# Another layout of the projection tasks over the steps of a strip in a block-local attention kernel

**Trace summary.** How to read it: one execution, slowest core, us unless ns; L and a number is a source line. 1 busy time by engine, 2 the same in 40 slices (tenths; PEclk the granted TensorE clock), 3 DMA queues, 4 the chain that set the end, 5 groups by cost and what they waited for, 6 DMA issues and landing times.

```text
span 6640.7 us, 312242 instructions
## 1 busy us (share of the span) xinstructions
PE 5200.5 (78%) x134837; PEld 3948.4 (59%) x134837; DVE 3580.2 (54%) x6371; ACT 2252.0 (34%) x4702; POOL 1805.8 (27%) x1704
## 2 busy tenths in 40 slices
PE   0078888888878888788888888788888888888887
PEld 0056666666666666666666666666666666666665
DVE  5645555555545555555555555555555555455554
ACT  0023333333333333333333333333333333333333
POOL 2212232222222223223232222222232232323232
PEclk9989999898989898888989998898999899898988
DMA  7644444434444444444444444444444443434444
GB/s 266 254 128 127 127 134 132 133 120 134 127 137 123 126 131 134 135 123 137 123 140 120 132 132 126 140 121 138 122 131 136 129 135 120 146 116 136 124 131 129
DMA packets 406404, 905.67 MB, mean 136 GB/s; under 512 B 54197, under 2 KB 262399, under 8 KB 404735
## 3 DMA queue, kind: packets, MB, share of 16 engines
q1 hardware_dynamic: 359103, 652.71, 32.0%
q0 software_dynamic: 45888, 232.32, 11.2%
HBM read 564.44 MB, written 320.41 MB: 133 GB/s over the span
## 4 chain that ended last, share of the span: by engine, by line
PE 44%; DMA 33%; issue 8%; DVE 6%; SPq 5%; ACT 2%; POOL 1%; DVEq 0%; ACTq 0%; POOLq 0%
PE pvb L629 10%; DMA qs<-q_mem 6%; PE proj L521 6%; PE stb L606 6%; PE mxb L594 6%; DMA q_mem<-qnat 5%; DMA k_mem<-knat 5%; DMA b_mem<-qnat 5%; PE proj L551 5%; PE stb L611 5%; DMA bl<-b_mem 4%; PE proj L533 4%; PE proj L503 4%; DMA s_mem<-nmt 3%; DVE vt L826 3%
## 5 line engine op out<-in xcount | busy, mean ns | idle before, releaser
L769 ACT ACTIVATE prob<-stb 128x512 f32<-128x512 f32 (+1 forms) x2496 | 1288.7, 562 | 1699.3 <-PE stb L611 1697.3
L914 DVE TENSOR_REDUCE nm<-mxb 128x2 f32<-128x392 f32 x2320 | 1202.0, 560 | 883.0 <-PE mxb L594 882.1
L459 POOL TENSOR_TENSOR ostage<-osc,ostage 128x256 f32<-128x256 f32 x576 | 421.5, 732 | 3779.3 <-DVE osc L924 3777.2
L629 PE MATMUL pvb<-prob,vt 128*32 128x64 f32 (+1 forms) x27648 | 1156.3, 254 | 92.7 <-issue 90.5
L629 PE MATMUL pvb<-prob,ones 128*32 128x64 f32 (+1 forms) x27648 | 1128.5, 250 | 67.9 <-issue 67.7
L606 PE MATMUL stb<-bl,bhot 66*64 66x512 f16 (+1 forms) x4992 | 998.7, 399 | 232.0 <-DMA bl<-s_mem 206.1
L920 DVE RECIPROCAL rr<-pvb 128x256 f32<-128x256 f32 x576 | 1008.7, 1751 | 211.0 <-PE pvb L629 210.8
L611 PEld LDWEIGHTS stb<-qs,ks 128*64 128x64 f16 x19968 | 871.1, 116 | 313.7 <-issue 118.0
L611 PE MATMUL stb<-qs,ks 128*64 128x128 f16 (+1 forms) x19968 | 988.0, 223 | 74.4 <-issue 74.4
L594 PE MATMUL mxb<-ks,qs 128*64 128x128 f16 x18560 | 765.1, 227 | 253.3 <-DMA bl<-b_mem 217.1
L629 PEld LDWEIGHTS pvb<-prob,vt 128*32 128x32 f32 x27648 | 708.7, 116 | 395.8 <-issue 393.1
(11 more groups left out here) (68 smaller groups left out, 3969.6 us busy)
## 6 DMA issues: line engine op xcount, KB each, us to landing
ks<-k_mem SPq DMA_DIRECT2D x588, 208.0 KB, 3.6
qs<-q_mem SPq DMA_DIRECT2D x582, 192.0 KB, 4.0
k_mem<-knat SPq DMA_DIRECT2D x196, 416.0 KB
ostage<-in_x POOLq DMA_DIRECT2D x98, 768.0 KB, 5.7
q_mem<-qnat SPq DMA_DIRECT2D x194, 384.0 KB
b_mem<-qnat SPq DMA_DIRECT2D x194, 384.0 KB
out_x<-ostage POOLq DMA_DIRECT2D x96, 768.0 KB, 5.3
qs<-in_x SPq DMA_DIRECT2D x64, 768.0 KB, 7.0
```

Of the source, the lines that this page charges most:

```text
L459: nc.gpsimd.tensor_tensor(here, osc[:, w % 2], here, ALU.add).then_inc(res_done, 1)
L629: mm = nc.tensor.matmul(o, v, prob[:, g, h].rearrange("p r q -> p (r q)")[:, c0:c0 + n], start=(blk == m and m % 2 == 0 and g == 0 and kin ...
L769: nc.scalar.activation(prob[:, g, :, r0:r0 + n, :], stb[g][:].rearrange("p (h r q) -> p h r q", h=GH, r=2)[:, :, r0:r0 + n, :], ACT.Exp).t ...
L914: nc.vector.tensor_reduce(nm[:, m // 6, 2 * s:2 * s + 2, m % 6], windows, axis=AX.XY, op=ALU.max, negate=True).then_inc(max_done, 1)
```

**Timings so far.**

| | before |
|---|---|
| time, median of 3 runs | 6677.8 us (6644.59 to 6688.07) |
| profiled execution, its time | 6642.24 us |
| profiled execution, its span | 6640.7 us |
| TensorE matmuls busy | 5200.5 us (78%) |
| VectorE busy | 3580.2 us (54%) |
| ScalarE busy | 2252.0 us (34%) |
| GpSimd busy | 1805.8 us (27%) |
| mean granted TensorE clock | 0.906 of full speed |
| DMA queues | 905.67 MB, mean 136 GB/s |

**Reference program.**

```python
q = einsum('bchw,oc->bohw', gn(x), q_weight)             # 8 x 8 blocks
k, v = split(unfold(einsum('bchw,oc->bohw', gn(x), kv_weight), 14, halo=3))
attn = einsum('bnqd,bnkd->bnqk', q, k) * SCALE
attn = attn + pos_embed_rel(q, height_rel, width_rel)    # rel. logits of q
attn = softmax(attn, axis=-1)
out = x + fold(einsum('bnqk,bnkd->bnqd', attn, v))
```

**Patch.** The tasks of a strip are laid out anew over its steps. All four query tasks now belong to the strip two ahead and stand in steps 7 to 11; before, two of them stood in steps 0 and 1 of the strip before their use. The four logit tasks stand one in a step, in steps 1 to 4, and stood in pairs in steps 2 and 3. The key tasks move from steps 6, 7, 9 and 10 to 0, 3, 5 and 6. SyncE's list is put in the order of the new tasks, and both query loads are issued together at the start of a strip. The maxima of a strip start nine blocks ahead, and steps 8 and 9 have two of them, the second behind the tasks.

```diff
-    steps[0] = [("Q", 1, 1, 0)]
-    steps[1] = [("Q", 1, 1, 1)]
-    steps[2] = [("B", 1, 0, 0), ("B", 1, 0, 1)]
-    steps[3] = [("B", 1, 1, 0), ("B", 1, 1, 1)]
-    steps[4] = [("N", 0, 1), ("V", 1, 0)] + ([("W", 1, 0)] if t == NB - 1 else [])
-    steps[5] = [("V", 0, 3)] + ([("W", 0, 3)] if t == 0 else [])
-    steps[6] = [("K", 2, 0, 0)]
-    steps[7] = [("K", 2, 0, 1)]
-    steps[8] = [("V", 1, 1)] + ([("W", 1, 1)] if t == NB - 1 else []) + ([("Z", 0)] if t == NB - 2 else [])
-    steps[9] = [("K", 2, 1, 0)]
-    steps[10] = [("K", 2, 1, 1)]
-    steps[11] = [("N", 1, 0), ("Q", 2, 0, 0)]
-    steps[12] = [("V", 1, 2)] + ([("W", 1, 2)] if t == NB - 1 else []) + [("Q", 2, 0, 1)] \
-        + ([("Z", 1)] if t == NB - 2 else [])
+    top, edge = t == 0, t == NB - 2
+    low = t == NB - 1
+    steps[0] = [("V", 0, 3)] + ([("W", 0, 3)] if top else []) + [("K", 2, 0, 0)]
+    steps[1] = [("B", 1, 0, 0)]
+    steps[2] = [("B", 1, 0, 1)]
+    steps[3] = [("N", 0, 1), ("K", 2, 0, 1), ("B", 1, 1, 0)]
+    steps[4] = [("V", 1, 0)] + ([("W", 1, 0)] if low else []) + [("B", 1, 1, 1)]
+    steps[5] = [("K", 2, 1, 0)]
+    steps[6] = [("K", 2, 1, 1)]
+    steps[7] = [("Q", 2, 0, 0)]
+    steps[8] = [("V", 1, 1)] + ([("W", 1, 1)] if low else []) + ([("Z", 0)] if edge else [])
+    steps[9] = [("Q", 2, 0, 1)]
+    steps[10] = [("N", 1, 0), ("Q", 2, 1, 0)]
+    steps[11] = [("Q", 2, 1, 1)]
+    steps[12] = [("V", 1, 2)] + ([("W", 1, 2)] if low else []) + ([("Z", 1)] if edge else [])
...
-LEAD = 5
-
-
-def max_of(s):
-    if s < NB - 8:
-        return 0, s + 8
-    return (1, s - LEAD) if s >= LEAD else None
+AHEAD = 9
+MAXIMA = {0: [(0, 9)], 1: [(0, 10)], 2: [(0, 11)], 6: [(1, 0)], 7: [(1, 1)], 8: [(1, 2), (1, 3)], 9: [(1, 4), (1, 5)],
+          10: [(1, 6)], 11: [(1, 7)], 12: [(1, 8)]}
...
-                    store_q(0, p0 + at(t - 1, ("Q", 2, 0, 1)), n + 16)
                     sp.wait_ge(st_done, s0 + (t * STEPS + 1))
                     sp.sem_inc(passed_sp, 1)
                     load_q(nxt, 0)
-                    store_q(1, p0 + at(t, ("Q", 1, 1, 1)), n + 32)
                     load_q(nxt, 1)
-                    move_b(nxt, 0, p0 + at(t, ("B", 1, 0, 1)), n + 48)
-                    move_b(nxt, 1, p0 + at(t, ("B", 1, 1, 1)), n + 64)
-                    move_shift(now, 1, p0 + at(t, ("N", 0, 1)), n + 96)
-                    move_k((t + 2) % NB, 0, p0 + at(t, ("K", 2, 0, 1)), n + 112)
+                    move_b(nxt, 0, p0 + at(t, ("B", 1, 0, 1)), n + 16)
+                    move_shift(now, 1, p0 + at(t, ("N", 0, 1)), n + 48)
+                    move_k((t + 2) % NB, 0, p0 + at(t, ("K", 2, 0, 1)), n + 64)
+                    move_b(nxt, 1, p0 + at(t, ("B", 1, 1, 1)), n + 80)
+                    move_k((t + 2) % NB, 1, p0 + at(t, ("K", 2, 1, 1)), n + 96)
                     if t == NB - 2:
-                        move_z(0, p0 + at(t, ("Z", 0)), n + 128)
+                        move_z(0, p0 + at(t, ("Z", 0)), n + 112)
                         n = n + 16
-                    move_k((t + 2) % NB, 1, p0 + at(t, ("K", 2, 1, 1)), n + 128)
-                    move_shift(nxt, 0, p0 + at(t, ("N", 1, 0)), n + 160)
+                    store_q(0, p0 + at(t, ("Q", 2, 0, 1)), n + 112)
+                    move_shift(nxt, 0, p0 + at(t, ("N", 1, 0)), n + 144)
+                    store_q(1, p0 + at(t, ("Q", 2, 1, 1)), n + 160)
...
-                        block_of = max_of(s)
-                        if block_of is not None:
-                            ahead, m = block_of
-                            if ahead and m == 0:
-                                for g in range(GROUPS):
-                                    pe.wait_ge(moved_q[g], q0 + (t + 2) * MQ)
-                                    pe.wait_ge(moved_b[g], b0 + (t + 2) * MB)
-                                    pe.wait_ge(moved_k[g], k0 + (t + 2) * MK)
-                                if t == NB - 1:
-                                    pe.wait_ge(moved_z, z0 + 4 * MZ)
-                            maxima((t + ahead) % NB, m, m0 + (24 * t + 24 * ahead + 2 * m))
+                        for k, (ahead, m) in enumerate(MAXIMA.get(s, [])):
+                            if k == 0:
+                                if ahead and m == 0:
+                                    for g in range(GROUPS):
+                                        pe.wait_ge(moved_b[g], b0 + (t + 2) * MB)
+                                        pe.wait_ge(moved_k[g], k0 + (t + 2) * MK)
+                                    if t == NB - 1:
+                                        pe.wait_ge(moved_z, z0 + 4 * MZ)
+                                maxima((t + ahead) % NB, m, m0 + (24 * t + 24 * ahead + 2 * m))
                         for item in PLANS[t][s]:
                             task(t, item, p0 + at(t, item), at(t, item),
...
+                        for k, (ahead, m) in enumerate(MAXIMA.get(s, [])):
+                            if k == 1:
+                                maxima((t + ahead) % NB, m, m0 + (24 * t + 24 * ahead + 2 * m))
```

More of the change, by code:

```diff
@@ L324, in _ @@
             move_shift(0, 0, PROAT["N", 0, 0], 192)
+            store_q(0, PROAT["Q", 1, 0, 1], 208)
+            store_q(1, PROAT["Q", 1, 1, 1], 224)
             with sp.Fori(0, IMGS) as b:
@@ L328, in _ @@
                 s0 = sp.snap(b * (NB * STEPS))
-                n0 = sp.snap(b * (16 * (10 * NB + 2)) + 192)
+                n0 = sp.snap(b * (16 * (10 * NB + 2)) + 224)
                 for t in range(NB):
@@ L641, in _ @@
                     pe.wait_ge(moved_z, 2 * MZ)
-                    for m in range(8):
+                    for m in range(AHEAD):
                         maxima(0, m, 2 * m)
```

**Forecast.** TensorE together with SyncE's serial move queue was taken as the bound; per strip -0.6 - 2.1 - 2 + 3 = about -1.7, with fewer half-clock stretches about -2 us, times 96 about -190, so 6480 us, 8 in 10 between 6270 and 6720.

**Effect.** New time over old: 1.0276, so slower.

The change made the kernel slower: 6835.58 us (median of 4 runs, 6808.01 to 6871.91) against 6661.19 us for the kernel before (median of 4 runs, 6628.81 to 6688.07). The ratio is 1.0276, with a 95% interval of 1.0231 to 1.0321, and the forecast was 6480 us.

What follows compares the result with a forecast made beforehand.

Steps and rivals of the forecast that it cites:

- the wait for their loads: TensorE's wait for q_mem: query tiles stored in the strip before should shrink it from 2.1 to perhaps 1.5 us a strip.
- the wait of the scores for the moved shift: TensorE's wait for s_mem: the shift goes out before the last query store, so its 2.1 us a strip should go.
- the stalls of TensorE's sequencer: Sequencer holding up the weighing, 1.7 us a strip: spreading small matmuls should remove half the sequencer's stalls, about 2 us.
- the queue of moves: Four SyncE moves, steps 2 to 6: about 20 us against TensorE's 14 to 15; wait grows from 2.1 to about 5.
- The store waits in it: Mean store waits of SyncE's four successive moves, taken as 3.8, 1.7, 2.3 and 3.8 us within the about 20 us.
- fewer half-clock stretches: TensorE's half clock behind waits: fewer such stretches take the strip's sum from about -1.7 to about -2 us.
- a way to the slow side: Crowded stores hold step 6 over 8 us; ScalarE, awaiting the key move, holds exponentials: about 6800 us; slower given 0.19.

**Why the prediction was wrong.**

The main cause of the loss: the new layout puts four moves through DRAM one behind the other on SyncE (first group's logits, shift, first keys, second group's logits), and TensorE wants the last of them at step 6 of 13, for the first maxima of the next strip (raw scores that need the moved logits). That wait of TensorE rose from 2.1 to 7.5 us a strip, by 5.4 us in each of 96 strips or about 520 us, more than the change saves. With the first maxima a step later and nothing else changed, the kernel took 6461 us and was 2.4% faster than the kernel before (ratio 0.9756, interval 0.9714 to 0.9798).

- Right: queries stored a strip earlier shrink the wait for their loads. 2.1 to 1.5 us was forecast, and 2.1 to 1.5 us was measured.
- Right: the wait of the scores for the moved shift goes. It was 2.1 us a strip and does not show any more.
- Wrong in size: one logit task in a step was to halve the stalls of TensorE's sequencer (idle time with nothing in the profile that it waits for), by 2 us a strip. They fell from 4.7 to 3.8 us, by 0.9. The one row of stalls that the prediction worked from is 1.7 us a strip, of which half is 0.85; 2 us is about half of all the stalls. With the logit tasks in pairs in the new layout, and the moves in the order that goes with it, they were 4.6 us, so spreading seems to be what brings it, but it brings less.
- Wrong in size, and the step that failed: the queue of moves was named, with its mechanism, but put at about 20 us against 14 to 15 us of TensorE's work, a wait of about 5 us. The wait measured 7.5 us. From the end of the first group's logits on TensorE to the last landing 24.4 us passed on average over 31 strips, and TensorE had 17.2 us in between, 15 of matmuls as forecast and the rest stalls. So the length of the queue was the term that was too small. The store waits in it were good (11.6 us forecast, 12.4 measured). The sum lacked the way from TensorE through ScalarE and VectorE to the first store, 1.4 us, and left about 8.4 us for issuing and the last landing, where 10.6 us were spent: 6.1 on SyncE's issues, 2.7 from the last issue to its landing, and the rest between SyncE's instructions.
- Wrong: fewer half-clock stretches were to give 0.3 us more. The one long wait takes that back: behind a wait of 6.9 us the granted clock was 0.50 for the next 5.5 us, and the mean clock stayed at 0.906.

By the measured terms a strip changes by -0.6 - 2.1 - 0.9 + 5.4 + 0.3 (a new short wait of the maxima for VectorE) = +2.1 us, about 200 us for 96 strips; the spans differ by 229.6 us and the medians by 174 us. The forecast had -2 us a strip. The prediction also named a way to the slow side, with crowded stores, a wait of over 8 us at step 6 and a ScalarE that holds the exponentials until the keys are moved. Its time, 6800 us, came near, but its reasons are only half of it, so the nearness is in part luck: a store's wait was hardly longer than before (4.0 us against 3.8 for the logits), and the held ScalarE was not what ended the wait. Moving the second group's keys a step later, which set ScalarE free, made the kernel slower (ratio 1.0455) and left the wait at 7.6 us.

The order of the queue is no way out either. With the second group's logits moved ahead of the keys, their wait halved to 3.8 us, a wait of 4.0 us for the exponentials took its place, and the time rose to a ratio of 1.0472. What helped was to hide one store's round trip (both stores in flight at once: 0.9943) or to give TensorE more work ahead of the wait (0.9756).

Still open is a part of why delaying both the maxima and the second keys gave 0.9965 and not less than 0.9756. The wait for the logits grew there from 1.5 to 4.2 us while the one for the exponentials fell from 2.5 to 0.2 us; the stalls grew by 0.8 us and TensorE's matmul time by 0.5 us, at a lower granted clock (0.926 against 0.936). Why the stalls and the clock changed is not shown.

**What to carry to other kernels.**

When a layout puts store-and-reload moves close together on one in-order queue, add up the whole chain from the producer's last instruction to the last landing (hand-over, issuing, store round trips, landing) and set it against the work that the consumer has in between. If the chain is longer, move the consumer back or put two stores in flight; swapping the order here only changed who waited. Work taken from in front of such a wait and put behind it does not make the wait end earlier, so freeing one engine there can make the kernel slower: with 0.9 us of matmuls less in front of it, the strip grew by 0.9 us.

**What was not expected of the hardware.**

TensorE stops, for up to 5.6 us at a time, in the middle of a group of small matmuls, with nothing in the profile's rows that it waits for. These stalls cost 4.7 us a strip before the change, 3.8 us with one logit task in a step and 4.6 us with pairs. In the kernel before, one of 5.60 us lay in a stretch in which the DMA engines were busy for 0.85 of the time. The DMA packets of the trace point to a cause. One of their queues brings instructions, in packets of 16 KB. Between 2000 and 4080 us the kernel before has 60 of these stalls that are longer than 1 us, and each of them ends 1.1 to 1.8 us after the end of such a packet; the changed kernel has 45, each of which ends 1.2 to 1.8 us after one. The packets are about 5.7 us apart on average, so chance does not give this. It looks as if TensorE had run out of instructions, but no run tested it.
